# A four-layer graph network on one core: the table of steps before the normalization of x, and the turned tables after both projections

### What is the reference?

```python
h = jnp.maximum(_layernorm(x, axis=-1), 0.0)
x = x + _L0_gnn_ref(h, Wq, bq, ..., src, dst)      # attention over edges
...
q = (feats @ Wq + bq).reshape(n, H, D)
k = (feats @ Wk + bk).reshape(n, H, D)
v = (feats @ Wv + bv).reshape(n, H, D)
score = jnp.sum(k[src] * q[dst], axis=-1)
score = jnp.exp(jnp.clip(score / SCALE, -5.0, 5.0))
wv = jax.ops.segment_sum(v[src] * score[..., None], dst, num_segments=n)
z = jax.ops.segment_sum(score, dst, num_segments=n)
...
# three more layers of the same kind: normalize, take by src, sum by dst, add to x
```

### Which lines change?

The table of steps is computed ahead of the centring of x on VectorE. The first part is normalized next, then the packed tile numbers are made, and the second part is centred and normalized after these. The float copy of the gathered sources (`sf`) follows the second part. ScalarE copies the two broadcast rows before it takes the first root, takes the second root after the first projection, and copies all four turned tables after both projections. TensorE turns the two rows of the step table ahead of the projections, projects both parts, and then turns the four tables.

```diff
 # ScalarE
-            root(0)
             for n, to in enumerate((off_p, w_p)):
                 act.wait_ge(s_bc, n + 1)
...
             nc.scalar.copy(bc[:, :], ps[:, 7, 0:3 * D]).then_inc(s_bcs, 1)
+            root(0)
             proj_act(act, 0, 0)
+            root(1)
+            proj_act(act, 0, 1)
...
             copy_table(0)
             first_indices(act, 0)
-            root(1)
-            proj_act(act, 0, 1)
             for t in range(1, 4):
                 copy_table(t)
 # TensorE
-            proj_pe(pe, 0, 0)
-
             pe.wait_ge(s_pool, 5)
             pe.wait_ge(s_cidx, 1)
             nc.tensor.transpose(ps[0:SB, 6, 0:P], cs[:, 2, :], ident[:, :])
             nc.tensor.transpose(ps[0:SB, 6, P:2 * P], cs[:, 3, :], ident[:, :]).then_inc(s_packt, 1)
+
+            for part in range(2):
+                proj_pe(pe, 0, part)
...
-            turn_table(0)
-            pe.wait_ge(s_bcc, TABLE_FROM[1])
-            proj_pe(pe, 0, 1)
-            for t in range(1, 4):
+            for t in range(4):
                 turn_table(t)
 # VectorE
             dve.wait_ge(s_rows, 2)
-            dve.wait_ge(s_x, 32)
-            inverse(0, center(xs, 0, y, q))
-            norm_relu(0, y).then_inc(PJ[0]["ready"], 1)
-            second = center(xs, 1, y, q)
-
             dve.wait_ge(s_bcs, 2)
...
             v.tensor_copy(cs_i[:, :], cs[:, 3, :]).then_inc(s_cidx, 1)
-            dve.wait_ge(s_eg2, 16 * SB)
-            v.tensor_copy(sf, sg).then_inc(s_tabs, 1)
-            inverse(1, second)
-            norm_relu(1, y).then_inc(PJ[0]["ready"], 1)
-
+            dve.wait_ge(s_x, 32)
+            inverse(0, center(xs, 0, y, q))
+            norm_relu(0, y).then_inc(PJ[0]["ready"], 1)
             dve.wait_ge(s_packt, 1)
...
                                    ALU.mult, ALU.add).then_inc(s_packed, 1)
+
+            inverse(1, center(xs, 1, y, q))
+            norm_relu(1, y).then_inc(PJ[0]["ready"], 1)
+            dve.wait_ge(s_eg2, 16 * SB)
+            v.tensor_copy(sf, sg).then_inc(s_tabs, 1)
 
             dve.wait_ge(s_eg, 16 * SB)
```

### Where does the old version spend its time?

The page is one execution under the profiler, slowest core; times in us unless marked ns, Lnnn a source line. Parts: engine busy times, 40 slices in busy tenths (PEclk is TensorE's granted clock), DMA queues, the critical chain, the costliest instruction groups (busy, mean ns, idle before and its releaser), DMA issues.

```text
span 7730.6 us, 181568 instructions
## 1 busy us (share of the span) xinstructions
PE 6261.6 (81%) x51869; PEld 5415.8 (70%) x51877; DVE 3751.0 (49%) x10268; ACT 2347.5 (30%) x6314; POOL 5488.5 (71%) x5659
## 2 busy tenths in 40 slices
PE   5777789898866777777779999999999677777776
PEld 4777778787755555555569999999999555555555
DVE  5567766666664454444443333333333333333333
ACT  2111111111123444444422222222222344444443
POOL 3777777777735777777747777777777077777776
PEclk7555565656557887778855555555555577777777
DMA  2222222222211111111112222222222011111112
GB/s 66 64 62 60 62 65 64 65 64 65 64 42 42 40 40 40 40 40 40 40 33 39 39 39 39 39 39 39 39 39 39 21 40 40 40 41 40 40 40 44
DMA packets 457139, 354.99 MB, mean 46 GB/s; under 512 B 355362, under 2 KB 363817, under 8 KB 455113
## 3 DMA queue, kind: packets, MB, share of 16 engines
q0 software_dynamic: 180800, 278.50, 16.2%
q1 hardware_dynamic: 275945, 70.84, 4.4%
HBM read 336.74 MB, written 39.32 MB: 49 GB/s over the span
## 4 chain that ended last, share of the span: by engine, by line
DMA 30%; PE 19%; POOL 16%; issue 16%; DVE 11%; ACT 4%; DVEq 3%; ACTq 1%; POOLq 0%; SPq 0%; another core or an unknown queue 0%
DMA gat<-rows,idx 19%; POOL gat L454 16%; DMA gat<-kv_rows,idx 10%; PE ps L638 6%; PE ps L604 4%; PE ps L589 4%; ACT acc L503 2%; PE ps L404 2%; DVE acc L557 2%; DVEq L557 2%; DVE prod L1844 1%; PE ps L743 1%; DVEq L546 1%; PE ps L771 1%; ACT idx L487 1%
## 5 line engine op out<-in xcount | busy, mean ns | idle before, releaser
L454 POOL DMA_INDIRECT gat<-rows,idx x4008 | 3871.1, 966 | 1610.6 <-issue 1038.7
L454 POOL DMA_INDIRECT gat<-kv_rows,idx x1616 | 1589.1, 983 | 520.3 <-issue 445.6
L771 PEld LDWEIGHTS ps<-qy,oht 128*128 128x128 f32 x6464 | 1484.0, 322 | 94.9 <-issue 3.4
L743 PE MATMUL ps<-msg,oh 128*128 128x69 f32 (+1 forms) x6480 | 1462.6, 403 | 5.2 <-DVE msg L1533 3.0
L771 PE MATMUL ps<-qy,oht 128*128 x6464 | 1448.8, 402 | 2.5 <-issue 1.6
L743 PEld LDWEIGHTS ps<-msg,oh 128*128 128x128 f32 x6480 | 1425.5, 322 | 8.1 <-DVE msg L1533 3.2
L638 PE MATMUL ps<-acc 128*128 128x256 bf16 x3384 | 1058.9, 403 | 401.9 <-ACT acc L503 292.7
L503 ACT CAST acc<-ps 128x512 bf16<-128x512 f32 x1692 | 986.7, 583 | 912.3 <-PE ps L638 911.0
L683 DVE TENSOR_TENSOR acc<-acc 128x512 bf16<-128x512 bf16 x846 | 367.5, 434 | 1065.2 <-DMA gat<-rows,idx 1047.3
L604 PEld LDWEIGHTS ps<-acc 128*128 128x128 bf16 x12936 | 692.0, 113 | 212.4 <-issue 1.1
L759 PE MATMUL ps<-identb,oh 128*128 128x128 bf16 x3240 | 489.4, 304 | 424.5 <-DVE oh L523 422.3
(11 more groups left out here) (360 smaller groups left out, 5798.6 us busy)
## 6 DMA issues: line engine op xcount, KB each, us to landing
gat<-rows,idx POOLq DMA_INDIRECT x4008
att<-attr_s SPq DMA_DIRECT2D x1620, 16.0 KB
gat<-kv_rows,idx POOLq DMA_INDIRECT x1616
attr_s<-in_edge_attr SPq DMA_DIRECT2D x100, 250.0 KB
kv_rows<-stage SPq DMA_DIRECT2D x1, 1792.0 KB, 8.1
kv_rows<-stage SPq DMA_DIRECT2D x1, 1344.0 KB, 6.7
rows<-acc SPq DMA_DIRECT2D x1, 1344.0 KB, 6.3
rows<-qy SPq DMA_DIRECT2D x1, 1344.0 KB, 6.3
```

Source lines behind the costliest of these rows:

```text
L454: nc.gpsimd.indirect_dma_start(to[:, k, u, 0:width], None, table, bass.IndirectOffsetOnAxis(ap=idx[:, k, u:u + 1], axis=0)).then_inc(s["la ...
L743: mm = nc.tensor.matmul(ps[:, 4 + k % 2, u * width:(u + 1) * width], oh[:, k, u, :], rhs(u), start=True, stop=True)
L771: mm = nc.tensor.matmul(ps[:, 2 + b, u * D:(u + 1) * D], oht[:, b, u, :], qf[:, bass.ds(places[u] * D, D)], start=first is None, stop=True ...
```

### What were the times without the change?

| what | value |
|---|---|
| device time, median of three | 7728.14 us |
| the profiled execution: its own time, its span | 7732.37 us, 7730.6 us |
| busy: PE, DVE, ACT, POOL | 81%, 49%, 30%, 71% |
| first projection, first copy of its input on ScalarE | at 66.00 us |
| second projection, last copy of its results ends | at 136.1 us |
| POOL's gathers of the first layer, L454 | 1616, 1589.1 us busy, 520.3 us idle, of it 26.8 us on the stored rows |
| POOL's waits for messages, L1533 | 10.4 us in 34 waits, longest 0.3 us |

### What was predicted before the run?

The prediction took GpSimd's gathers to pace the first layer, the first waiting for stored k and v rows. A 20.8 us later projection minus 2.9 us of moved copies gave 17.9 us net delay; forecast 7746.0 us, range 7737 to 7754.

### Did it help?

New time over old: 1.0024, so close to no change.

The changed kernel takes 7742.33 us (median of 12 runs, 7728.20 to 7749.47) against 7727.28 us for the kernel before (median of 12 runs, 7719.39 to 7739.29). The ratio is 1.0024, 95% interval [1.0016, 1.0031]: slower by 15 us. The profiled execution of the changed kernel took 7747.11 us, with a span of 7745.2 us.

The account below looks back on a forecast made before the run.

Parts of the forecast that it names:

- The table would last 11.9 us: VectorE's table of steps: begins at 63.6 us instead of 69.87, lasts 11.9 us, ends at about 75.5.
- the first part's normalization 11.3 us after it: VectorE centres and normalizes the first part only after the table, 11.3 us, so its projection starts 20.8 us later.
- Its projection would take 36.9 us: First part's projection on ScalarE and TensorE: keeps its 36.9 us, starting at 86.8 instead of 66.0.
- The index gathers would come about 6 us earlier without a gain: GpSimd's index gathers: about 6 us earlier, but the first part's projection did not wait for them.
- The net delay of the first gather: First layer's kv rows and first gather: 20.8 - 2.9 = 17.9 us later, gathers from about 161 instead of 143.06.
- The term for the broadcast rows: Start of VectorE's table: possible once both broadcast rows are copied, at 63.6 us instead of 69.87.
- The first table's copies: ScalarE's copies of first turned table and indices between the projections: 2.9 us, moved behind the second part, off the kv rows.
- three groups of gathers would cover the later start of the sums: First layer's loop: first sums come 20.9 us later, which the three groups of gathers ahead should cover.
- The delay would reach the end nearly whole: Later layers follow in series, so what moves in the first 160 us reaches the end nearly whole.
- a loss of more than 0.2%: Whole kernel: class slower, chance 0.70, with the 0.2% bound at 7743.6 us; same 0.27, faster 0.03.
- For the table work it cost nothing: VectorE's late table work: ends near 142, before the second projection ends near 154, and so costs nothing.

### Why was the prediction right on the slowdown, and where a step missed?

The main cause is the order on VectorE. The changed kernel centres and normalizes the first part of x only after the table of steps, so the first projection began at 85.13 us in place of 66.00 and the last rows were projected at 152.17 in place of 136.10, and everything up to the first gather of the first layer, which waits for the projected and stored rows, moved with it. With the table put first alone, and the tables turned where they had been, the kernel was 22.9 us slower; with the tables turned last alone it was not told apart from the kernel before (ratio 1.0009, interval 0.9999 to 1.0018), against 1.0024 (1.0016 to 1.0031) for the whole change, and its trace had the first gather of the second layer 0.2 us later than before, where the whole change had it 18.3 us later (both counted from the last instruction that the kernels have in common ahead of the change).

What is behind it is idle time that the old order used. VectorE needs two rows broadcast by TensorE and copied by ScalarE before it can begin the table. Before, it centred the first part in that time; in the changed kernel it stood still for 11.25 us, and did the same centring, 11.3 us with the normalization, after the table. TensorE was busy for only 1.75 us of the stretch from 66 to 87 us, where it had been busy for 18.38 us before.

The steps of the forecast, one by one:

- The table would last 11.9 us and the first part's normalization 11.3 us after it: measured 11.9 (61.97 to 73.89) and 11.3 (73.80 to 85.09). Its projection would take 36.9 us: measured 36.9 (85.13 to 122.00).
- The index gathers would come about 6 us earlier without a gain. They came 7.9 us earlier on the trace's clock (74.79 in place of 82.68), 6.65 us counted from the last common instruction, and the kernel was slower all the same. With the normalization delayed by a further 41.5 us, and the index gathers not, the kernel was 61.3 us above the kernel before, some 46 us more than the change alone.
- The net delay of the first gather was put at 17.9 us. It was 16.8 us from that last common instruction. The term for the broadcast rows was taken too long: the forecast read their end, 63.60 us, off a copy that had stood behind the first root on ScalarE, and without that wait the copies ended 0.5 us sooner relative to the same instruction. The first table's copies, which moved out from between the projections, were put at 2.9 us and gave back 3.0. The storing of the last rows took 6.5 us from the last copy to the first gather, before 7.0 us. On the trace's own clock the delay was 15.6 us, because the code ahead of the change, the same in both kernels, ended 1.2 us earlier in this execution.
- The step that failed was that three groups of gathers would cover the later start of the sums. The sums begin when VectorE weighs the first group's gathered v rows with their scores, which frees that group's buffer. They were forecast 20.9 us later and began 20.1 us later (first weighing at 174.24 in place of 154.19 us), the gathers only 15.6 us (158.65 in place of 143.06), and the lead between them, 11.1 us before, became 15.6 us. GpSimd had issued three groups, 15 us of gathers, and paused 1.95 us at the fourth, in place of the usual 0.30. It paused 1.20 us again at the eighth group; there VectorE was busy from 189.92 to 195.10 with a block of once-only work on the sort keys, and the fifth weighing came at 196.04, 9.4 us after the one before. The profile names no releaser for the two gathers ("issue"), but in the kernel the fourth group waits for the first weighing and the eighth for the fifth. These two gathers, at 175.40 and 197.19, began 0.74 and 0.73 us after the ends of the two weighings (174.66 and 196.46), and so did the same two when the tables alone were turned last (0.73 and 0.74 us). Beyond the usual 0.30 us, the pauses cost 1.65 and 0.90 us, about 2.5 us. They are also why turning the tables last gained so little: alone it brought the first gather forward by 4.3 us, of which 1.2 us were left at the 65th gather, and with the table first alone, the first table turned between the projections, both pauses were gone.
- The delay would reach the end nearly whole, since GpSimd sets the pace of the loop. It did: the first gather of the second layer was 17.1 us later by the trace's clock. The added 41.5 us showed as 40.9 us there.

The rows behind the failed step are the first weighing of the kernel before, and then the first and the fifth of the changed kernel:

```profile
154.19 0.42 DVE L1533 TENSOR_TENSOR msg<-gat,msg 128x256 f32<-128x256 f32 x1
```

```profile
174.24 0.42 DVE L1529 TENSOR_TENSOR msg<-gat,msg 128x256 f32<-128x256 f32 x1
...
196.04 0.42 DVE L1529 TENSOR_TENSOR msg<-gat,msg 128x256 f32<-128x256 f32 x1
```

The total came out near the forecast partly by luck, as two sizes missed in opposite directions: the first gather moved by less than 17.9 us, and the pauses added to it. The forecast was 7746 us, the time 7742.33. The forecast also gave a chance of 0.70 to a loss of more than 0.2%; the difference between the medians, 15.05 us, is 0.19%, while the ratio's estimate is 1.0024, so on which side of 0.2% it lies stays open.

One more wait comes from the order in the engines' programs. ScalarE took the second root, whose input was ready at 93.70 us, only after the whole first projection, at 121.88, and VectorE waited 28.46 us for it with its later table work behind it. The Trainium skill, "PSUM — Partial Sum Buffer", section "Engine vs sequencer instructions", calls the queues of ScalarE, VectorE and GpSimd strictly first in, first out; this wait of 28.46 us agrees. For the table work it cost nothing: that ended at 140.07 us, and the second projection at 152.17. For the second projection it had a price, since ScalarE then stood idle for 1.95 us until VectorE had finished the second part (its copy at 124.07 us). The kernel before had the same pause:

```profile
107.99 0.56 ACT L418 COPY gat<-h 128x448 f32<-128x448 f32 x1 [1.95 <-DVE h L1440]
```

So it is no part of the difference, and no run tries an earlier second root.

What stays open is what the tables turned last are worth. At the first gather of the second layer, counted from the last common instruction, they cost 0.2 us when moved alone and gain 3.2 us when moved behind the new order (18.3 in place of 21.5 us). The medians disagree even in the sign: 7.7 us slower when moved alone, and 15.1 us above the kernel before for the whole change in place of 22.9 for the table first alone, with intervals 12 to 19 us wide.

### What carries over to other kernels?

Before work is moved ahead on an engine, see what that engine did while it waited for the moved work's own input: here the old order filled an 11 us wait with the very work that the longest chain needed first. Follow each product to the wait that ends last, since index gathers that came 8 us earlier were worth nothing while the stored rows came 16 us later. When a loop's producer and consumer both start later, compare their delays with the ring of buffers between them: here a lead of the gathers over the sums that grew by 4.5 us, to 15.6, ran past the 15 us of gathers in three free buffers and turned into pauses of the producer.

### What did the runs show of the hardware?

The granted clock of TensorE fell much earlier in the kernel before than in the changed one, and the projection took the same time at either level. These are busy times in stretches of the kernel before: stretch, its length, busy time and instructions of PE, PEld, DVE, ACT and POOL, granted clock, DMA share, GB/s.

```profile
66.00:87.00 21.00, 18.38 (x52) 13.41 (x53) 15.33 (x17) 8.23 (x17) 3.40 (x4) 1.00 0.02 7
...
103.00:124.00 21.00, 16.17 (x48) 11.86 (x47) 6.67 (x13) 7.54 (x19) 10.22 (x11) 0.63 0.42 122
124.00:136.00 12.00, 11.06 (x33) 8.16 (x31) 11.69 (x10) 4.29 (x9) 0.00 (x0) 0.50 0.00 1
```

The same stretches of the changed kernel, and one more:

```profile
66.00:87.00 21.00, 1.75 (x8) 1.14 (x9) 20.02 (x28) 0.88 (x3) 10.38 (x7) 1.00 0.06 19
...
103.00:124.00 21.00, 15.32 (x41) 10.83 (x39) 1.81 (x3) 7.38 (x15) 6.60 (x7) 1.00 0.13 38
124.00:136.00 12.00, 10.26 (x30) 7.44 (x31) 11.76 (x11) 5.13 (x10) 0.00 (x0) 1.00 0.45 130
143.00:154.00 11.00, 9.41 (x28) 7.15 (x27) 1.26 (x4) 4.23 (x10) 0.00 (x0) 1.00 0.08 22
```

A round of the projection at either level, in the kernel before and then in the changed kernel:

```profile
127.95 6.34 PE L404 MATMUL ps<-w_kvqf,hT 65*128 65x256 f32 x14 [0.94 <-ACT hT L424]
```

```profile
135.25 6.34 PE L404 MATMUL ps<-w_kvqf,hT 65*128 65x256 f32 x14 [0.94 <-ACT hT L424]
```

In both kernels the first fall came while TensorE stood idle. Before, the clock went from 1.00 (2.4 GHz) to 0.50 (1.2 GHz) between 108 and 109 us, at the end of the 3.87 us between the two projections; in the changed kernel it was still 1.00 at 154 us and fell between 167 and 168 us, in the 8.33 us ahead of the loop's first products. TensorE's first row after each:

```profile
108.70 1.68 PE L396 MATMUL ps<-ident,gat 128*64 128x128 f32 x7 [3.87 <-ACT gat L418]
```

```profile
172.33 1.26 PE L570 MATMUL ps<-zeros 128*128 128x276 f32 x2 [8.33 <-DVE acc L562]
```

An idle stretch alone did not bring the fall: in the changed kernel TensorE also stood idle for 11.21 us ahead of its first projection, and the clock stayed at 1.00.

```profile
85.84 1.68 PE L396 MATMUL ps<-ident,gat 128*64 128x128 f32 x7 [11.21 <-ACT gat L418]
```

Nor did work bring it back at once: before, TensorE was busy for 11.06 of the 12 us from 124 to 136 us at 0.50. What decides it is not shown here. Fourteen f32 products took 6.34 us at 0.50 in the first of the two rows of a round and at 1.00 in the second, and the rounds began 8.77 us apart at both levels, so the clock did not change the projection's time. From 300 to 2,000 us its mean was 0.56 in both kernels.

The Trainium skill, "TensorE: Matmul & The Clock Gate", section "Back-to-back issue gap", gives an isolated gap between products of N/1.2 ns at the lower and about N/2.4 ns at the higher level, and says that in a stream of weight loads and products the spacing is set by both. By the isolated gaps, as an estimate, the row at 1.00 would be near half as long as the one at 0.50. These f32 rows, each product with a weight load, don't agree, and for them the measurement decides.
